# Attention probabilities scaled on GpSimd, and row normalisation moved within ScalarE's half steps

### What does this kernel compute?

```python
def self_attn(x):                        # on layernorm(x)
    scores = q @ k.T / sqrt(128)
    top_vals, top_idx = top_k(scores, 32)
    attn = softmax(sparse)               # sparse: -inf but for the top 32
    return lin(attn @ v, Wo, bo)
...
x = x + self_attn(layernorm(x))
x = x + cross_attn(layernorm(x), ctx_1024, ctx_1024)   # 16 heads, softmax(QK/sqrt(8)) V
x = x + expert_ffn(layernorm(x))         # argmax over 8 centroids, relu, sigmoid weight
```

### What does the change do?

In the passes that have a group e, the four scalings `probs * prob_inv` are done by GpSimd, between its addition of the attended rows of the pass before and its reciprocal deviation for group f. For groups 0 and 1 they stay on VectorE. On ScalarE `normed_x1(e)`, four activations, moves from the front of half step 5 to behind its exponentials, and `normed_x`, four activations, moves from behind the exponentials of half step 5 to behind those of half step 6 and `xn2_out(e)`.

```diff
--- before.py
+++ after.py
@@ -712,6 +712,14 @@
             wait_alone(eng, s["placed_step"], 5 * f + 5)
             eng.tensor_copy(slot[:, half(f) * G:(half(f) + 1) * G], placed[:, :, 0]).then_inc(s["slots_ready"], 1)
 
+        def probabilities(eng, e):
+
+            if later(e, 1):
+                wait_alone(eng, s["probs_transposed"], e)
+            for b in range(G):
+                eng.tensor_scalar(at(probs_n, b * S, S), at(probs, b * S, S), prob_inv[:, b:b + 1], 0.0,
+                                  ALU.mult, ALU.max).then_inc(s["probs_n_ready"], 1)
+
         def norm_rstd(pool, n, g):
             wait_alone(pool, s[f"ln{n}_moments"], G * (g + 1))
             pool.tensor_scalar(var_eps[n][:, :], moments[n][:, half(g) * G:(half(g) + 1) * G, 1], 1.0, EPS, ALU.mult, ALU.add)\
@@ -833,6 +841,9 @@
                 f, e, h = g - 1, g + 2, g + 3
                 if has_f:
                     add_attended(f, 3)
+                if has_e:
+                    wait_alone(pool, s["inv_ready"], e + 1)
+                    probabilities(pool, e)
                 if has_f:
 
                     norm_rstd(pool, 2, f)
@@ -1086,13 +1097,9 @@
                        .then_inc(s["probs_ready"], 1)
                 dve.wait_ge(s["probs_ready"], G * e + G)
                 dve.reciprocal(prob_inv[:, :], prob_sum[:, :]).then_inc(s["inv_ready"], 1)
-                dve.wait_ge(s["inv_ready"], e + 1)
-                if later(e, 1):
-                    dve.wait_ge(s["probs_transposed"], e)
-                for b in range(G):
-
-                    dve.tensor_scalar(at(probs_n, b * S, S), at(probs, b * S, S), prob_inv[:, b:b + 1], 0.0,
-                                      ALU.mult, ALU.max).then_inc(s["probs_n_ready"], 1)
+                if e < 2:
+                    dve.wait_ge(s["inv_ready"], e + 1)
+                    probabilities(dve, e)
 
             def attention_added(e):
 
@@ -1475,8 +1482,8 @@
                 first_half()
                 step(3, nothing, lambda: (scores_out(h), normed_feats()))
                 step(4, lambda: values_out(h), lambda: feats_out(g - 1))
-                step(5, lambda: normed_x1(e), normed_x)
-                step(6, nothing, lambda: xn2_out(e))
+                step(5, nothing, lambda: normed_x1(e))
+                step(6, nothing, lambda: (xn2_out(e), normed_x()))
                 step(7, lambda: affinity_exp(g - 1), lambda: cross_queries(e))
 
             xn_out(0)
```

### What does the profiler show before the change?

The page is one execution under the profiler, slowest core; times in us unless marked ns, Lnnn a source line. Parts: engine busy times, 40 slices in busy tenths (PEclk is TensorE's granted clock), DMA queues, the critical chain, the costliest instruction groups (busy, mean ns, idle before and its releaser), DMA issues.

```text
span 395.6 us, 11511 instructions
## 1 busy us (share of the span) xinstructions
PE 352.8 (89%) x3567; PEld 247.6 (63%) x3567; DVE 298.2 (75%) x1226; ACT 240.1 (61%) x527; POOL 195.7 (49%) x348
## 2 busy tenths in 40 slices
PE   5987989999999999999999889999988986999980
PEld 4766745645555654655654555566658875999980
DVE  6789957996898898898788857757657773666660
ACT  1474465766767676687677564744557563777740
POOL 4687410410650575376275276572748673345441
PEclk9899999999999999999999999999979998999996
DMA  4212201262141242242211122010131454233300
GB/s 124 71 25 76 64 3 26 52 158 50 29 135 25 52 125 67 51 128 61 51 28 56 25 87 58 25 45 0 57 85 59 116 179 142 81 95 89 98 30 0
DMA packets 30156, 26.97 MB, mean 68 GB/s; under 512 B 5891, under 2 KB 25479, under 8 KB 30096
## 3 DMA queue, kind: packets, MB, share of 16 engines
q1 hardware_dynamic: 26016, 19.59, 18.9%
q0 software_dynamic: 2784, 6.37, 4.7%
q10 hardware_dynamic: 1296, 0.28, 0.3%
HBM read 14.73 MB, written 8.01 MB: 57 GB/s over the span
## 4 chain that ended last, share of the span: by engine, by line
PE 60%; ACT 11%; issue 8%; DVE 5%; SPq 3%; POOL 1%; DMA 1%; DVEq 1%; ACTq 0%; POOLq 0%
PE s_bank L1569 15%; PE s_bank L429 5%; PE pvt_bank L1600 5%; PE s_bank L1576 4%; PE pvt_bank L443 4%; ACT weights L1316 4%; PE self_bank L443 3%; PE cross_bank L1525 3%; ACT self_room L1307 2%; PE cross_bank L1530 2%; PE cross_bank L1664 2%; PE att_bank L1616 2%; PE self_bank L1808 2%; ACT xn L1323 2%; PE cross_bank L1637 2%
## 5 line engine op out<-in xcount | busy, mean ns | idle before, releaser
L994 DVE TENSOR_REDUCE neg_hmax<-s_bank 128x4 f32<-128x512 f32 x128 | 82.1, 683 | 35.3 <-PE s_bank L1558 35.0
L1316 ACT ACTIVATE weights<-s_bank 128x512 f32<-128x512 f32 x128 | 69.5, 596 | 30.5 <-PE s_bank L1576 30.4
L1569 PE MATMUL s_bank<-q_room,k_room 32*128 32x512 f32 x256 | 77.6, 646 | 0.3
L1558 PE MATMUL s_bank<-k_room,q_room 32*128 32x512 f32 x256 | 75.5, 639 | 0.2 <-DVE neg_hmax L994 0.2
L516 POOL DMA_INDIRECT out<-x_in,k_room x39 | 37.9, 972 | 38.1 <-DVE x_in L478 35.5
L795 POOL TENSOR_TENSOR x<-x_bv,attended 128x128 f32<-128x128 f32 x32 | 14.5, 454 | 73.2 <-DVE attended L1021 73.2
L1600 PE MATMUL pvt_bank<-weights,xv 128*32 128x128 f32 x1024 | 42.3, 285 | 2.6 <-ACT hmax_t L1307 2.6
L463 DVE TENSOR_TENSOR q_room<-s_bank,b_cols 128x512 f32<-128x512 f32 x39 | 27.0, 691 | 23.1 <-PE s_bank L429 18.9
L429 PE MATMUL s_bank<-k_room,self_room 128*128 128x128 f32 x312 | 42.1, 279 | 0.0
L806 POOL DMA_INDIRECT routed_rows<-pay,slot x32 | 32.8, 1026 | 12.1 <-issue 7.0
L429 PEld LDWEIGHTS s_bank<-k_room,self_room 128*128 128x128 f32 x312 | 38.7, 195 | 0.0
(11 more groups left out here) (214 smaller groups left out, 747.1 us busy)
## 6 DMA issues: line engine op xcount, KB each, us to landing
k_room<-routed_rows SPq DMA_DIRECT2D x39, 130.0 KB, 2.1
w<-in_w SPq DMA_DIRECT2D x16, 256.0 KB
x_in<-in_x SPq DMA_DIRECT2D x8, 256.0 KB, 3.0
ctx_in<-in_ctx SPq DMA_DIRECT2D x8, 256.0 KB, 2.9
k_room<-k_room SPq DMA_DIRECT2D x128, 16.0 KB
q_room<-q_room SPq DMA_DIRECT2D x112, 16.0 KB
routed_rows<-blank SPq DMA_DIRECT2D x9, 130.0 KB
out<-x_in,k_room POOLq DMA_INDIRECT x39, 2.3
```

The source lines that it names most:

```text
L994: dve.tensor_reduce(neg_hmax[:, first:first + 4], bank.rearrange("p (h k) -> p h k", k=S), AX.X, ALU.max, negate=True).then_inc(s["s1_max" ...
L1316: act.activation(weights[:, u, :], s2_bank[:, (u % 2) * GS:(u % 2 + 1) * GS], ACT.Exp, scale=HEAD_SCALE).then_inc(s["s2_exp"], 1)
L1558: pe.matmul(s1_bank[:, (u % 2) * GS:(u % 2 + 1) * GS], natural(q_nat, g, j, strip(u)), masked(k_masked, K_RING, g, j, strip(u)), start=Tru ...
L1569: pe.matmul(s2_bank[:, (u % 2) * GS:(u % 2 + 1) * GS], natural(k_nat, g, j, u), masked(q_masked, Q_RING, g, j, u), start=True, stop=False)
```

### How fast was the old version?

| | us |
|---|---|
| time, median of three | 398.76 |
| profiled execution, its time | 397.37 |
| profiled execution, its span | 395.6 |
| TensorE busy, whole span | 352.8 (89%) |
| VectorE busy, whole span | 298.2 (75%) |
| ScalarE busy, whole span | 240.1 (61%) |
| GpSimd busy, whole span | 195.7 (49%) |
| from 120 to 150 us: TensorE, VectorE, ScalarE, GpSimd busy | 28.16, 26.82, 21.57, 14.63 of 30 |
| granted TensorE clock from 120 to 150 us | 1.00 |

### What was expected?

The prediction took TensorE to bound the kernel between about 60 and 235 us. Scalings +1.2, transposed maxima -2.6 and half step 6 +1.0 gave -0.4 us, 398.8 to 398.4 us; it predicted 398.3 us, range 395.0 to 401.3 us.

### Faster or slower?

The edit cost 3.0% of the run time.

The kernel takes 411.76 us after the change (median of ten runs, 407.15 to 413.95) against 398.73 us before (ten runs, 396.86 to 400.88). The ratio is 1.0305, with a 95% interval from 1.0268 to 1.0343: slower by 3%.

A forecast was written before the change was run, and what follows sets the result against it.

The forecast's parts named there:

- its own sum: Whole kernel: 1.2 - 2.6 + 1.0 = -0.4 us, from 398.8 to 398.4 us, no change.
- 0.53 us before TensorE transposes them: In the pass shown, VectorE's scalings end at 158.11 us, TensorE transposes at 158.64 us, so 0.53 us is spare.
- The step that failed: Four scalings on GpSimd, bounded at 0.44 us each, 1.76 us together, holding TensorE 0.35 us; put at 0.2 us a pass.
- priced like the others: All six passes with scalings on GpSimd were given the same 0.2 us loss, 1.2 us over six.
- win 2.6 us of TensorE's waits for the transposed maxima: Row normalisation of 1.65 us leaves the front of the transposed maxima; TensorE's five waits, 2.6 us, all counted as gained.
- cost 1.0 us: Other normalisation behind half step 6's exponentials: about 1.65 us against 1.40 us idle on ScalarE, 0.25 us in four passes.
- TensorE binds the whole pass and VectorE follows: Between about 60 and 235 us TensorE, busy 28.16 of 30 us, binds; VectorE's maxima wait for its matmuls.
- the time freed on VectorE would become waiting for TensorE: Scalings leaving VectorE free 0.88 us in each of six passes, 5.3 us in all, mostly becoming waiting for TensorE.
- The prediction's way to slower: GpSimd late before the transposes through shared memory port or queue: about 404 us; slower by over 1% had chance 0.11.

### Why was the prediction wrong?

The main cause of the loss: GpSimd needs 2.80 us for the four scalings that VectorE made in 0.88 us, and TensorE waits for them in front of its transposes in every pass, 11.3 us in six waits. With the scalings alone on GpSimd and ScalarE's order as it was, the kernel took 411.43 us against 399.04 us. With GpSimd making them a second time into a buffer that nobody reads, while TensorE read VectorE's, it took 399.23 us. So it is the wait and not the load. The prediction had 398.3 us (its own sum comes to 398.4), 411.76 us were measured.

Point by point:

- The prediction read from the trace that VectorE's scalings are done 0.53 us before TensorE transposes them. That was right for the middle passes. Worked out with 2.80 us in place of 0.88 us, the same sum gives a wait of 2.80 - 0.88 - 0.53 = 1.4 us, and 1.6 us were measured.
- The step that failed is the size of the scaling on GpSimd. It was bounded by an addition of two inputs, 0.44 us each, and then taken as cheaper, "with one input each they should be cheaper", which gave a loss of 0.2 us a pass. It is 0.71 us each, and the loss is 1.6 us a pass in five passes. Here an operation with one tensor and a scalar per row, and two operators, is dearer than an addition of two tensors. With one operator it was 0.60 us, and the kernel took 405.32 us; as one operation of two inputs over 128x512 the whole work was 1.04 us, and the kernel took 400.34 us. The Trainium skill, "GPSIMD Engine Reference", section 4.1, says that operations of one input run roughly at line rate on GpSimd, and those of two about half as fast as VectorE. For this form the trace differs: 712 ns against 281 ns on VectorE for 128x128, 2.5 times as long, and the measurement decides.
- The last pass with these scalings was priced like the others. There VectorE's scalings were already late, TensorE waited 1.2 us for them, and the wait became 3.2 us. The trace before held that 1.2 us, and it was not used.
- The clock was left out. In the profiled run it fell to half speed behind the fifth wait and within the sixth, for some 3.4 and 7 us. With matmuls in TensorE's waits, and everything else as changed, the kernel took 406.43 us, ratio 1.0187 against 1.0305: about 4.7 us of the loss are the clock's, 7.5 us the delay's, with some 2 us of doubt either way.
- Moving ScalarE's row normalisation was to win 2.6 us of TensorE's waits for the transposed maxima and to cost 1.0 us, a gain of 1.6 us. That gain did not come: with this order alone the kernel took 399.61 us against 399.04 us, ratio 1.0003 (0.9975 to 1.0032). The wait for the transposed maxima did go, but in half steps 5 and 6 VectorE is busy for 6.66 of 6.80 us, and its maxima stayed 3.50 and 3.76 us apart (3.49 and 3.75 us). That TensorE binds the whole pass and VectorE follows was wrong for those half steps, where VectorE works without a pause. How much of the 1.0 us of cost came is not shown by itself.
- That the time freed on VectorE would become waiting for TensorE is borne out: its idle time in front of the maxima rose from 35.3 to 50.3 us. That rise is more than the time freed, as it also holds TensorE's new waits.
- The prediction's way to slower was GpSimd held up by VectorE on a shared port, or late in its queue: one more microsecond in front of the transposes in six passes, 404 us. It had the right place, but too small a size (1.6 us in five passes and 3.2 us in one, and 411.76 us) and the wrong mechanism. GpSimd stood idle for 0.9 us before it began the scalings, so its queue was not late. When both engines scaled at the same time, each took 0.13 to 0.14 us longer for its four, which cost no time that can be measured.

### What carries over to other kernels?

Before work is handed to an idle engine, take the duration of that very form (operator count, scalar per row, shape) on that engine from a trace, and compare it with the slack in front of the instruction that reads it; a duration of another form is no bound. The idle share of an engine says nothing when its result is waited for in every pass, and it is the pass with the least slack that shows it first. Where a full TensorE begins to stand for a microsecond or two in each pass, add the clock to the sum, and before counting a wait as won, check that no other engine works without a pause in the same stretch.

### What did the runs show of the hardware that was not expected?

GpSimd took 0.71 us for a 128x128 scaling with a scalar per row and two operators, 0.60 us with one operator, and 1.04 us for a 128x512 multiplication of two inputs with the same scalars spread along the rows: four times the data in less than twice the time. What in the form makes it dear, beside the second operator, was not tried.

Waits of the same length did not always bring the clock down. In the profiled run of the changed kernel the first four waits of 1.6 us left it at 1.00, the fifth was followed by half speed. In that of the kernel with the scalings alone on GpSimd it fell behind the second to the sixth. It also fell without such a wait: in the profiled run with ScalarE's order alone TensorE shows as busy for 0.89 to 1.00 of every microsecond from 78 to 84 us, and the clock was still at half from 84 to 87 us. So a fall behind one wait, in one execution, does not show that the wait caused it; that matmuls put into the waits kept the clock at 1.00 there, and the kernel at 406.43 us, does.
